# x and attention's output turned by transposing transfers, block-diagonal k written by GpSimd, projection split, q moved to the end of the step

**Profile.** How to read it: one execution, slowest core, us unless ns; L and a number is a source line. 1 busy time by engine, 2 the same in 40 slices (tenths; PEclk the granted TensorE clock), 3 DMA queues, 4 the chain that set the end, 5 groups by cost and what they waited for, 6 DMA issues and landing times.

```text
span 2950.0 us, 71451 instructions
## 1 busy us (share of the span) xinstructions
PE 2833.4 (96%) x25794; PEld 2166.1 (73%) x25794; DVE 2069.3 (70%) x5429; ACT 1709.5 (58%) x4291; POOL 1783.9 (60%) x2188
## 2 busy tenths in 40 slices
PE   6999999999999999489999999999999999999998
PEld 5888888888888888456767767676676767767676
DVE  5888888888888888547566565666657566575664
ACT  5888888888888888434444444444444344444443
POOL 3666666666666666545556555555655556555563
PEclk9999999999999999789999999999999999999999
DMA  2443333333333333275657666576666657656562
GB/s 72 121 108 91 91 91 90 91 91 91 91 91 91 90 91 85 58 147 113 117 111 121 126 110 121 115 118 124 117 124 111 126 108 122 127 111 121 110 121 31
DMA packets 506293, 308.68 MB, mean 105 GB/s; under 512 B 354508, under 2 KB 454580, under 8 KB 505908
## 3 DMA queue, kind: packets, MB, share of 16 engines
q1 hardware_dynamic: 436820, 221.48, 31.5%
q0 software_dynamic: 69120, 82.62, 19.0%
HBM read 164.67 MB, written 76.02 MB: 82 GB/s over the span
## 4 chain that ended last, share of the span: by engine, by line
PE 53%; DVE 2%; issue 1%; ACT 1%; DMA 1%; POOL 0%; SPq 0%; ACTq 0%; POOLq 0%; DVEq 0%
PE ps_s L729 9%; PE ps_s L730 8%; PE ps_s L731 8%; PE ps_t L731 6%; PE ps_t L730 6%; PE ps_t L729 6%; PE ps_v L731 3%; PE ps_v L730 3%; PE ps_v L729 3%; PE ps_c L731 1%; PE ps_c L729 1%; PE ps_c L730 1%; ACT sb_g L681 1%; DVE sb_h_lo L1202 1%; DVE sb_z L1213 0%
## 5 line engine op out<-in xcount | busy, mean ns | idle before, releaser
L681 ACT ACTIVATE sb_g<-ps_s,sb_b1e 128x512 f32<-128x512 f32 (+1 forms) x768 | 458.7, 602 | 384.7 <-PE ps_s L731 279.5
L543 POOL DMA_INDIRECT sb_xg<-token_rows,sb_gidx x320 | 364.1, 1138 | 395.9 <-DVE sb_gidx L1183 308.1
L580 ACT ACTIVATE sb_xg<-ps_s,sb_mn 128x77 f32<-128x77 f32 x2048 | 469.4, 341 | 159.6 <-DVE sb_mn L989 157.4
L729 PE MATMUL ps_s<-sb_xT,sb_w_hi 128*128 128x512 f16 (+1 forms) x1536 | 520.7, 339 | 42.5 <-DMA sb_xT<-sb_xg 24.9
L533 POOL DMA_INDIRECT out_x<-sb_y,sb_toki x320 | 503.4, 1573 | 66.3 <-issue 66.3
L730 PE MATMUL ps_s<-sb_xT,sb_w_hi 128*128 128x512 f16 (+1 forms) x1536 | 518.6, 338 | 0.0
L731 PE MATMUL ps_s<-sb_xT,sb_w_lo 128*128 128x512 f16 (+1 forms) x1536 | 518.5, 338 | 0.0
L691 ACT ACTIVATE sb_y<-sb_z,sb_eww 128x256 f32<-128x256 f32 x320 | 162.5, 508 | 587.4 <-DVE sb_z L1213 585.3
L1202 DVE TENSOR_TENSOR sb_h_lo<-sb_g,sb_h_hi 128x512 f16<-128x512 f32 (+1 forms) x768 | 462.4, 602 | 26.4
L457 POOL TENSOR_TENSOR sb_xg<-sb_xg,sb_gp 128x616 f32<-128x616 f32 x256 | 355.5, 1389 | 157.0 <-ACT sb_xg L580 152.6
L729 PE MATMUL ps_t<-sb_w_hi,sb_h_hi 128*128 128x256 f16 x1536 | 418.7, 273 | 0.0
(11 more groups left out here) (171 smaller groups left out, 6652.2 us busy)
## 6 DMA issues: line engine op xcount, KB each, us to landing
sb_w1st<-in_w SPq DMA_DIRECT2D x32, 1024.0 KB, 5.2
sb_w2st<-in_w SPq DMA_DIRECT2D x32, 1024.0 KB, 5.8
sb_xin<-in_x SPq DMA_DIRECT2D x64, 256.0 KB
sb_res<-in_x SPq DMA_DIRECT2D x64, 256.0 KB, 3.2
out_x<-sb_x SPq DMA_DIRECT2D x64, 256.0 KB, 3.2
token_rows<-sb_rows SPq DMA_DIRECT2D x64, 256.0 KB, 2.5
sb_kblk<-sb_kc SPq DMA_DIRECT2D x512, 9.6 KB, 1.9
sb_xg<-token_rows,sb_gidx POOLq DMA_INDIRECT x320, 2.9
```

The lines of the kernel that those rows point to most:

```text
L543: pool.indirect_dma_start(xg[:, j, :], None, token_rows, bass.IndirectOffsetOnAxis(gidx[:, par, j:j + 1], 0)).then_inc(gathered[j], 16)
L580: ins = act.activation(ex[:, j % 2, SK * h:SK * h + SK], ps_s[:, h // HB, SK * (h % HB):SK * (h % HB) + SK], ACT.Exp, bias=mn[:, j % 2, h: ...
L681: act.activation(g32[:, f % 2, 0:n], up_bank(f)[:, 0:n], ACT.Gelu, bias=b1e[:, par, f:f + 1], scale=1.0 / WS).then_inc(gelu_done, 1)
L729: pe.matmul(o, a_hi, b_hi, start=first, stop=False)
```

**Timings so far.**

- median of 3 runs: 2956.57 us (2950.24 to 2957.48)
- the profiled execution: 2951.79 us
- its span: 2950.0 us
- PE busy: 2833.4 us (96%)
- PEld busy: 2166.1 us (73%)
- DVE busy: 2069.3 us (70%)
- ACT busy: 1709.5 us (58%)
- POOL busy: 1783.9 us (60%)
- mean traffic of the DMA engines: 105 GB/s

**Task.**

```python
def attention(x, ctx, group_prob, mask):              # per batch: x 256x256, ctx 77x256
    q = split_heads(layernorm(x) @ wq + bq, 16)       # 16 heads of 16
    k = split_heads(ctx @ wk + bk, 16)
    v = split_heads(ctx @ wv + bv, 16)
    logits = q @ k.T / sqrt(16) + (1.0 - mask) * -1e9 # per head 256x77
    attn = softmax(logits) * group_prob
    return merge_heads(attn @ v) @ wo + bo

x = x + attention(x, ctx_1024, fside, mask)
xt = layernorm(x).reshape(16384, 256)
probs = softmax(xt @ gate_w + gate_b)                 # 32 experts
top_w, top_i = top_k(probs, 2)
# each expert takes at most 1229 tokens, in token order
he = gelu(xe @ w1 + b1)                               # 256 -> 1024
ye = he @ w2 + b2                                     # 1024 -> 256
x = x + (ye of the token's two experts * normalised top_w)
```

**Patch.** x and attention's output are rounded to f16 (ScalarE) and their remainders formed (VectorE) before they are turned; both halves of a tile are then turned by one transposing transfer, two transfers per batch for each of the two matrices, issued from SP. The f32 transposes on TensorE and the PSUM copies behind them go away. The block-diagonal k is written by two GpSimd products per batch, k broadcast over four heads times a 0/1 mask (`C_HEAD`), in place of eight transfers. The projection is done in two parts, one for each 128 rows. On TensorE v's product moves ahead of scores of unit four, q's product behind them, to the end of the step; on ScalarE the exponentials of unit four come ahead of q's high half.

```diff
+C_HEAD = C_ONE + P
+C_END = C_HEAD + HB
...
+    c[:, C_HEAD:C_HEAD + HB] = (p[:, None] // DH) % HB == np.arange(HB)[None, :]
...
-        xnT_hi = sb("xnT_hi", [P, DC, S], F16)
-        xnT_lo = sb("xnT_lo", [P, DC, S], F16)
+        xn16 = sb("xn16", [P, TT, 2 * D], F16)
+        xnT = sb("xnT", [P, TT, 4, P], F16)
...
-        aT_hi = sb("aT_hi", [P, TT, DC, P], F16)
-        aT_lo = sb("aT_lo", [P, TT, DC, P], F16)
+        att16 = sb("att16", [P, TT, 2 * D], F16)
+        aT = sb("aT", [P, TT, 4, P], F16)
...
-                    sp.wait_ge(k_lo_done, s.n + 1)
-                    if after(UNITS * (s.n - 1)):
-                        sp.wait_ge(s_done, UNITS * (s.n - 1))
-                    for h in range(HC):
-                        sp.dma_start(kblk[DH * h:DH * h + DH, s.par, :, :, SK * (h % HB):SK * (h % HB) + SK],
-                                     kc[DH * h:DH * h + DH, :, :, :]).then_inc(k_spread[s.par], 16)
+                    sp.wait_ge(xn_lo_done, s.n + 1)
+                    if after(s.n):
+                        sp.wait_ge(q_done, s.n)
+                    for t in range(TT):
+                        sp.dma_start_transpose(out=xnT[:, t, :, :], in_=xn16[:, t, :]).then_inc(xnT_turned, 16)
...
+                c = s.back(2)
+                if c.exists():
+                    sp.wait_ge(att_lo_done, c.n + 1)
+                    if after(c.n):
+                        sp.wait_ge(proj_done, c.n)
+                    for t in range(TT):
+                        sp.dma_start_transpose(out=aT[:, t, :, :], in_=att16[:, t, :]).then_inc(aT_turned, 16)
...
+            def spread_k(a, c):
+
+                if not a.exists():
+                    return
+                pool.wait_ge(k_lo_done, a.n + 1)
+                if after(UNITS * (a.n - 1)):
+                    pool.wait_ge(s_done, UNITS * (a.n - 1))
+                pool.tensor_tensor(kblk[:, a.par, c, :, :].rearrange("p m (h k) -> p m h k", h=HB), bcast(kc[:, c, :, :], 2, HB),
+                                   bcast(bcast(cst[:, C_HEAD:C_HEAD + HB], 1, 2), 3, SK), ALU.mult).then_inc(kblk_done, 1)
...
                 group_probs(b, 1)
+                spread_k(a, 0)
...
                 group_probs(b, 2)
+                spread_k(a, 1)
...
-                if c.exists():
-                    act.wait_ge(aT_done, c.n + 1)
-                    if after(c.n):
-                        act.wait_ge(proj_done, c.n)
-                    act.activation(aT_hi[:, :, :, :].rearrange("p t c q -> p (t c q)"), ps_b[:, :], ACT.Copy).then_inc(aT_hi_done, 1)
...
+                if a.exists():
+                    act.wait_ge(xn_done, a.n + 1)
+                    if after(a.n):
+                        act.wait_ge(xnT_turned, 16 * TT * a.n)
+                    act.activation(xn16[:, :, 0:D], xn[:, :, :], ACT.Copy).then_inc(xn_hi_done, 1)
...
-                if a.exists():
-                    act.wait_ge(xnT_done, a.n + 1)
-                    if after(a.n):
-                        act.wait_ge(q_done, a.n)
-                    act.activation(xnT_hi[:, :, :].rearrange("p c s -> p (c s)"), ps_b[:, :], ACT.Copy).then_inc(xnT_hi_done, 1)
                 probs_copy(b, 0)
                 if b.exists():
                     exp_unit(b, 2)
 
+                if o.exists():
+                    act.wait_ge(norm_done, UNITS * (o.n + 1))
+                    if after(o.n):
+                        act.wait_ge(aT_turned, 16 * TT * o.n)
+                    act.activation(att16[:, :, 0:D], att[:, o.par, :, :], ACT.Copy).then_inc(att_hi_done, 1)
+                probs_copy(b, 1)
+                if d.exists():
+                    act.wait_ge(top_done, d.n + 1)
+                    if after(d.n - 1):
+                        act.wait_ge(scattered[d.par], 16 * TT * K * d.pair)
+                    for t in range(TT):
+                        ins = act.activation(wrd[:, d.par, t, 1:2], top[:, t, 0:1], ACT.Exp, bias=top[:, t, 1:2], scale=-1.0)
+                    ins.then_inc(edl_done, 1)
+                if c.exists():
+
+                    act.wait_ge(nb2_done, c.n + 1)
+                    if after(c.n):
+                        act.wait_ge(row_lo_done, c.n)
+                    for t in range(TT):
+                        ins = act.activation(xn2[:, t, :], x1[:, c.par, t, :], ACT.Identity, bias=nb2[:, t:t + 1], scale=rs2[:, t:t + 1])
+                    ins.then_inc(xn2_done, 1)
+                if b.exists():
+                    exp_unit(b, 3)
                 if a.exists():
                     act.wait_ge(q_done, a.n + 1)
                     if after(UNITS * (a.n - 1)):
                         act.wait_ge(s_done, UNITS * (a.n - 1))
                     act.activation(q_hi[:, a.par, :, :].rearrange("p c s -> p (c s)"), ps_b[:, :], ACT.Copy,
                                    scale=1.0 / WS).then_inc(q_hi_done, 1)
-                probs_copy(b, 1)
-                if d.exists():
-                    act.wait_ge(top_done, d.n + 1)
-                    if after(d.n - 1):
-                        act.wait_ge(scattered[d.par], 16 * TT * K * d.pair)
-                    for t in range(TT):
-                        ins = act.activation(wrd[:, d.par, t, 1:2], top[:, t, 0:1], ACT.Exp, bias=top[:, t, 1:2], scale=-1.0)
-                    ins.then_inc(edl_done, 1)
                 if c.exists():
-
-                    act.wait_ge(nb2_done, c.n + 1)
-                    if after(c.n):
-                        act.wait_ge(row_lo_done, c.n)
-                    for t in range(TT):
-                        ins = act.activation(xn2[:, t, :], x1[:, c.par, t, :], ACT.Identity, bias=nb2[:, t:t + 1], scale=rs2[:, t:t + 1])
-                    ins.then_inc(xn2_done, 1)
                     act.wait_ge(xn2_done, c.n + 1)
                     if after(c.n - 1):
                         act.wait_ge(rows_stored[c.par], 16 * c.pair)
                         act.wait_ge(x2T_turned[c.par], 16 * TT * c.pair)
                     act.activation(rows16[:, c.par, :, 0:D], xn2[:, :, :], ACT.Copy).then_inc(row_hi_done, 1)
-                if b.exists():
-                    exp_unit(b, 3)
 
...
                 u = unit(b, j)
                 t, c = j // DC, j % DC
+                if j < DC:
+                    pe.wait_ge(kblk_done, DC * b.n + j + 1)
                 if j == 0:
-                    pe.wait_ge(k_spread[b.par], 16 * HC * (b.pair + 1))
...
+            def project(c, d, t):
+                if not c.exists():
+                    return
+                pe.wait_ge(aT_turned, 16 * TT * (c.n + 1))
+                if d.exists() and after(d.n):
+                    pe.wait_ge(cs_done, d.n)
+                po = ps_c[:, D * t:D * t + D]
+                for k in range(DC):
+                    three(po, aT[:, t, k, :], aT[:, t, 2 + k, :], w_hi[:, 3, k, :], w_lo[:, 3, k, :], k == 0, False)
+                ins = pe.matmul(po, c16[:, 3, :], brow16[:, B_O:B_O + D], start=False, stop=True)
+                if t == TT - 1:
+                    ins.then_inc(proj_done, 1)
+
...
+                project(c, d, 0)
...
                     pe.wait_ge(x2T_turned[d.par], 16 * TT * (d.pair + 1))
-                    if c.exists():
-                        pe.wait_ge(aT_lo_done, c.n + 1)
+                    pe.wait_ge(q_lo_done, min(s.n, NB))
...
+                project(c, d, 1)
...
-                if a.exists():
-                    pe.wait_ge(xn_done, a.n + 1)
-                    if c.exists():
-                        pe.wait_ge(aT_lo_done, c.n + 1)
-                    if d.exists():
-                        pe.wait_ge(lg_done, d.n + 1)
-                    for k in range(DC):
-                        for t in range(TT):
-                            ins = pe.transpose(ps_b[:, S * k + P * t:S * k + P * t + P], xn[:, t, P * k:P * k + P], ident)
-                    ins.then_inc(xnT_done, 1)
 
...
-                if a.exists():
-                    pe.wait_ge(xnT_lo_done, a.n + 1)
-                    for m in range(DC):
-                        for k in range(DC):
-                            three(ps_b[:, S * m:S * m + S], w_hi[:, 0, k, P * m:P * m + P], w_lo[:, 0, k, P * m:P * m + P],
-                                  xnT_hi[:, k, :], xnT_lo[:, k, :], k == 0, False)
-                        ins = pe.matmul(ps_b[:, S * m:S * m + S].rearrange("p (t s) -> p t s", t=TT), brow16[:, B_Q + P * m:B_Q + P * m + P],
-                                        bcast(c16[:, 3, :], 1, TT), start=False, stop=True)
-                    ins.then_inc(q_done, 1)
-
...
-                if o.exists():
-                    pe.wait_ge(norm_done, UNITS * (o.n + 1))
-                    if a.exists():
-                        pe.wait_ge(q_lo_done, a.n + 1)
-                    for t in range(TT):
-                        for k in range(DC):
-                            ins = pe.transpose(ps_b[:, P * (DC * t + k):P * (DC * t + k + 1)], att[:, o.par, t, P * k:P * k + P], ident)
```

(136 more changed lines are left out.)

**Forecast.** GpSimd was to replace TensorE as bound: 12.8 + 1.2 + 5.2 = 19.2 us, with waits about 19.6 us per step, 1.4 us over today; 64 steps lose 90 us, some regained, giving 3040 us (2955 to 3090).

**Outcome.** Change in run time: +8.6%.

The changed kernel took 3207.37 us (3205.44 to 3214.14), the kernel before 2956.37 us in the same measurement: ratio 1.0856, 95% interval 1.0842 to 1.0871. That is slower by 251 us, above the forecast range, which ended at 3090 us. The profiled execution's span is 3208.1 us.

A forecast was written before the change was run, and what follows sets the result against it.

The forecast's parts named there:

- GpSimd replaces TensorE as the bound: First stage: two new products per batch, 5.2 us, bring GpSimd to about 19.6 us per step, 1.4 us over today.
- 12.8 + 1.2: GpSimd per step before the new products: 12.8 us busy, plus 1.2 us in gaps around its scatters.
- the 17.1 us that I gave TensorE: TensorE's first-stage step after eight f32 transposes per batch, 1.1 us, go away.
- the 0.4 us added for waits: GpSimd's in-order waits for exponentials and statistics, taking its step from 19.2 to about 19.6 us.
- the 18.2 us of the step before: First-stage step of the kernel before, from 100 us holding 5.5 batches of GpSimd products.
- TensorE sets the pace, so 1.1 us less of its work is 1.1 us less per step: First stage: TensorE, busy 98.17 of 100 us, bounds the step; removing its transposes would leave 17.1 us.
- The transfers have a good part of a step before their readers: Per batch, four turning transfers added and eight small ones dropped; each lands well before its reader, no cost counted.
- ScalarE and VectorE only exchange PSUM for SBUF: Rounding and subtraction for x and attention's output read SBUF instead of PSUM, otherwise the same; no cost counted.
- Moving q to the end can add no gain: q's product at the step's end, its halves needed by the next scores; no gain counted.

The follow-up runs named there:

- the fastest variant: Changed kernel with former places of q, v, rows' halves and unit four's exponentials, projection whole, both halves of x ahead of k's: 3025.56 us.
- the old order: Changed kernel with former places of q's and v's products, q's halves, unit four's exponentials and rows' halves; transfers, GpSimd products, split projection kept: 3078.87 us.

**Why the prediction was right in its direction and wrong in its cause and size.**

The forecast was 3040 us, 2955 to 3090 us, with GpSimd as the new bound; the changed kernel took 3207.37 us, against 2956.37 us before.

**The main cause** is the place of the token rows' halves, ahead of transposing transfers that the gate needs. The change formed them after the exponentials of unit four and q's halves, at the very end of the step, and the prediction had no term for it. In TensorE's order the gate stands ahead of the scores of unit two, from which a chain leads back to the exponentials of unit four: the delay comes round once in every step. TensorE waited 84.2 us for the turned rows (1.1 us before), and behind one such stall its granted clock fell to 0.57. With the rows' halves alone put back the kernel took 3049.49 us instead of 3207.37: 158 of the 251 us lost.

**"GpSimd replaces TensorE as the bound."** Wrong. With the two products per batch cut to 2 of 77 columns the kernel took 3203.47 us, the same within the spread. The term was mis-sized: I took each product as 2 x 616 columns and 2.6 us; it is 616 columns (2 x 4 x 77) and took 1.45 us. With that size the sum is 12.8 + 1.2 + 2.9 = 16.9 us per step, under the 17.1 us that I gave TensorE, and with the 0.4 us added for waits 17.3 us, under the 18.2 us of the step before. The prediction's own reasoning with the right size would have ended on the faster side. That it forecast the right direction was luck.

**"TensorE sets the pace, so 1.1 us less of its work is 1.1 us less per step."** Not borne out. TensorE was busy 98.17 of 100 us, but between units two and three another chain was just as long: scores, their minimum, eight exponentials, and then the next scores, as there is one score buffer. Before, from the timelines of VectorE, ScalarE and TensorE:

```profile
604.20 0.80 DVE L989 TENSOR_REDUCE sb_mn<-ps_s 128x8 f32<-128x616 f32 x1 [0.57 <-PE ps_s L760]
...
605.03 1.84 ACT L580 ACTIVATE sb_xg<-ps_s,sb_mn 128x77 f32<-128x77 f32 x8
606.71 0.65 ACT L635 ACTIVATE sb_xnT_hi<-ps_b 128x512 f16<-128x512 f32 x1
...
606.92 0.44 PE L756 MATMUL ps_s<-sb_kblk,sb_q_hi 64*128 64x308 f16 x4
```

The transposes of x filled the time in which the exponentials of unit two ran: these ended at 606.87 us, and the next scores began at 606.92. Less TensorE work could not start them earlier. In the changed kernel:

```profile
599.98 0.80 DVE L998 TENSOR_REDUCE sb_mn<-ps_s 128x8 f32<-128x616 f32 x1 [2.64 <-PE ps_s L781]
...
601.67 0.30 ACT L640 ACTIVATE sb_kc<-ps_a 128x154 f16<-128x154 f32 x1 [2.04 <-PE ps_a L860]
601.87 0.62 ACT L646 ACTIVATE sb_xn<-sb_xn 128x512 f16<-128x512 f32 x1
602.39 1.83 ACT L599 ACTIVATE sb_xg<-ps_s,sb_mn 128x77 f32<-128x77 f32 x8
...
604.27 0.44 PE L777 MATMUL ps_s<-sb_kblk,sb_q_hi 64*128 64x308 f16 x4 [0.95 <-ACT sb_xg L599]
```

TensorE now waits there, 0.9 to 1.0 us at a time in every variant, against 2.4 us in the whole stage before. And the change made this chain longer: x's high half stood behind the exponentials of unit two on ScalarE, and now it stands ahead of them, behind k's. From 400 to 1100 us these exponentials began 0.04 us after the end of the minimum in the kernel before, 1.58 us after it in the changed kernel, 0.41 us with the projection whole, and 0.5 us with the projection whole and x's half moved ahead of k's. The mean distance between the minima of units two and three was 3.99 us before and 4.40 to 5.58 us in all variants. At the least, 64 x 0.41 = 26 us, an estimate: no run puts x's high half back behind the exponentials. Where attention's transposes stood, between units four and one, the saved work can have come back: in the fastest variant that distance was 4.65 us instead of 5.41. A busy share near 100% did not say where removed work comes back.

**"The transfers have a good part of a step before their readers."** Wrong for the turned rows. They were not among the transfers that I looked at, because the change did not add them, only moved what feeds them. One step of the kernel before:

```profile
615.08 2.54 SPq L397 DMA_TRANSPOSE sb_x2T<-sb_rows  x2
...
620.33 0.18 PE L729 MATMUL ps_b<-sb_g_hi,sb_x2T 128*128 128x32 f16 x1
```

The two transposing transfers take about 1.25 us of SP's time each, and in the changed kernel they landed 2.8 us after issue, so the slack was just over 1 us. On average from 400 to 1100 us the first was issued 2.66 us after the start of unit four's minimum before and 4.80 us after it in the changed kernel, 2.1 us later. The transfers of x held in the changed kernel, where TensorE waited for them once, for 4.7 us, because q's product had moved to the end. With the old order put back and the transfers kept, TensorE waited 74.8 us for x.

**"ScalarE and VectorE only exchange PSUM for SBUF."** Wrong for ScalarE in the place of x's high half, as told above, and for VectorE in time. The low half of attention's output took 0.68 us from PSUM and takes 1.27 us from SBUF, in every variant, and it stands ahead of the minimum of unit four. The interval between the minima of units three and four grew by 0.58 us, from 4.26 to 4.84 us; 64 x 0.58 = 37 us if all of it stays in the step, which was not tried alone.

**"Moving q to the end can add no gain."** It was counted as free, and it was not: TensorE waited 70.9 us for q's low half. Against that, q's old place cost 74.8 us of waiting for x. With the rows' halves early, the kernel took 3049.49 us with the new places of q, v and the exponentials and 3078.87 us with the old ones; with the projection whole and x's high half early as well, 3049.83 us with the new places and 3025.56 us with the old ones and x's low half early too.

**The second part of the projection** was not in the sum. Put back in front, with nothing else changed, it gave 3111.88 us, 95 us less, much of it from the same wait for the rows. On top of the rows' halves it gave nothing: 3049.83 us with both put back and x's high half moved ahead of k's.

What stays open: the 93 us between 3049.49 and 2956.37 us, and the 71 us that the fastest variant still loses. What the traces show there is the waits for exponentials, for q's low half or for x, and the longer subtraction, less the TensorE work saved. No run isolates them from each other, and none shows how much of them comes with the transfers or with GpSimd's products wherever these stand.

**What to carry to other kernels.**

When a change reorders a pipelined step, follow each moved instruction to what it feeds, transfers above all, even if that transfer isn't part of the change, and count its slack in the trace before: here about 1 us was left and the move took 2.1 us. Do the same for what each engine now does ahead of a short chain, as ScalarE here ahead of the exponentials. Then look for the loop that goes once around the step: here every engine was less busy than before or as busy, and none more. Check an operand's shape in the code before its duration is estimated, and treat 98% busy as one near-bound among several until a second loop has been ruled out.

**What the runs showed of the hardware.**

The same subtraction, 128x512 from f32 and f16 to f16, took 680 ns with one input in PSUM, although GpSimd ran a product beside it, 682 ns with both in SBUF while GpSimd idled, and 1266 ns with both in SBUF while GpSimd ran a product. The first, in the kernel before, VectorE and GpSimd:

```profile
616.47 0.68 DVE L1044 TENSOR_TENSOR sb_aT_lo<-ps_b,sb_aT_hi 128x512 f16<-128x512 f32 x1
```

```profile
615.80 1.38 POOL L457 TENSOR_TENSOR sb_xg<-sb_xg,sb_gp 128x616 f32<-128x616 f32 x1 [2.20 <-ACT sb_xg L580]
```

The two others, in the kernel after:

```profile
603.03 0.68 DVE L1099 TENSOR_TENSOR sb_xn<-sb_xn 128x512 f16<-128x512 f32 x1
...
609.23 1.27 DVE L1135 TENSOR_TENSOR sb_att<-sb_att 128x512 f16<-128x512 f32 x1
```

```profile
608.56 1.39 POOL L464 TENSOR_TENSOR sb_xg<-sb_xg,sb_gp 128x616 f32<-128x616 f32 x1
609.90 1.68 POOL L483 TENSOR_TENSOR sb_kblk<-sb_kc,sb_cst 128x616 f16<-128x616 f16 x1
```

The subtraction began at 609.23 us inside GpSimd's product, and ended about 0.55 us after that product's end (609.95 us); the GpSimd product behind it, begun at 609.90, took 1.68 us, while the other of the step, at 605.64 us, took 1.21 us. With the block-diagonal products cut to 2 of 77 columns they took 0.22 us at the least and 0.69 us at the most, the same 0.47 us apart, and the subtraction still took 1.27 us. So each seems to hold the other up for the rest of its instruction. The Trainium skill, page "SBUF — State Buffer", section "Who interferes with whom", says that a VectorE instruction with two SBUF inputs contends with a GpSimd instruction that reads SBUF, that the lock is exclusive, and that with at most one SBUF input, outside the two-port modes, it doesn't contend. These rows agree: 1266 ns beside a product with two SBUF inputs, 680 ns with one.

Two more numbers: a GpSimd product of 616 columns took 1.21 us with f16 inputs and output where nothing held it up, against 1.38 us in f32. And behind the stall from 616 to 620 us, in which TensorE was busy for 2.25 us, the granted clock was 0.80 for 2 us and 0.57 for the next 3 us, so that this stall was paid for twice; behind the one a step later it was 1.00.
